# Single hidden state write, four-row input products and a reordered attention in a recurrent-and-transformer kernel

**Profile.** How to read it: one execution, slowest core, us unless ns; L and a number is a source line. 1 busy time by engine, 2 the same in 40 slices (tenths; PEclk the granted TensorE clock), 3 DMA queues, 4 the chain that set the end, 5 groups by cost and what they waited for, 6 DMA issues and landing times.

```text
span 152.0 us, 3843 instructions; the slowest of 8 cores (150.6 to 152.0 us)
## 1 busy us (share of the span) xinstructions
PE 142.6 (94%) x1509; PEld 117.9 (78%) x1509; DVE 92.9 (61%) x366; ACT 82.3 (54%) x225; POOL 19.9 (13%) x40
## 2 busy tenths in 40 slices
PE   6999899999789799999999999999999899999991
PEld 5667567778466478876789999988677678999990
DVE  3147887877778769743238857796277413853711
ACT  3033556675477375747545545856662754564541
POOL 7612000000001300001040141000000104014000
PEclk9999999999999999999999999999999999999998
DMA  5999950000000000000000000000000000000001
GB/s 142 204 299 306 335 192 0 6 0 4 0 4 2 0 0 0 4 0 4 0 0 0 4 0 2 0 4 2 0 0 4 0 0 0 4 0 0 4 0 52
DMA packets 1377, 6.01 MB, mean 40 GB/s; under 512 B 176, under 2 KB 400, under 8 KB 1104
## 3 DMA queue, kind: packets, MB, share of 16 engines
q1 hardware_dynamic: 1200, 5.54, 12.2%
q10 hardware_dynamic: 160, 0.23, 0.7%
HBM read 5.57 MB, written 0.20 MB: 38 GB/s over the span
## 4 chain that ended last, share of the span: by engine, by line
PE 73%; DVE 16%; ACT 5%; issue 3%; POOL 0%; DVEq 0%
PE psum L832 13%; PE psum L515 13%; PE psum L813 5%; PE psum L767 4%; PE psum L817 4%; PE psum L814 4%; DVE i_cell L1074 2%; PE psum L742 2%; PE psum L676 2%; PE psum L680 2%; PE psum L758 2%; ACT cell_tanh L366 2%; PE psum L706 2%; PE psum L751 2%; DVE i_kept L1071 2%
## 5 line engine op out<-in xcount | busy, mean ns | idle before, releaser
L515 PE MATMUL psum<-idle 128*128 128x512 f32 (+1 forms) x113 | 36.5, 446 | 1.2 <-DVE idle L954 1.2
L448 ACT ACTIVATE act_h<-psum,ffn_w 128x256 f32<-128x256 f32 x48 | 22.5, 473 | 18.1 <-PE psum L817 18.1
L832 PE MATMUL psum<-ffn_w,act_h 128*128 128x96 f32 x192 | 27.9, 271 | 0.0
L832 PEld LDWEIGHTS psum<-ffn_w,act_h 128*128 128x128 f32 x192 | 25.0, 191 | 0.1
L515 PEld LDWEIGHTS psum<-idle 128*128 128x128 f32 x113 | 20.7, 205 | 5.0 <-DVE idle L954 1.2
L813 PE MATMUL psum<-xh,w_high 128*128 128x256 f32 x48 | 17.3, 361 | 0.2
L817 PE MATMUL psum<-xl,w_high 128*128 128x256 f32 x48 | 13.8, 288 | 0.0
L310 POOL TENSOR_TENSOR ln_rstd<-ln_var,half_neg 128x2 f32<-128x2 f32 x8 | 5.6, 698 | 61.1 <-DVE ln_var L1136 61.0
L814 PE MATMUL psum<-xh,w_low 128*128 128x256 f32 x48 | 13.5, 280 | 0.0
L416 ACT ACTIVATE neg_high<-psum,const 112x256 fp32r<-112x256 f32 x24 | 9.8, 472 | 4.9 <-PE psum L680 4.8
L431 ACT ACTIVATE probs_T<-psum 128x384 f32<-128x384 f32 x24 | 10.1, 492 | 3.9 <-PE psum L758 3.9
(11 more groups left out here) (177 smaller groups left out, 308.6 us busy)
## 6 DMA issues: line engine op xcount, KB each, us to landing
ffn_w<-in_ffn SPq DMA_DIRECT2D x2, 1544.0 KB, 16.4
att_w<-in_att SPq DMA_DIRECT2D x2, 432.0 KB, 11.9
const<-in_const SPq DMA_DIRECT2D x1, 761.5 KB, 8.4
lstm_w<-in_lstm SPq DMA_DIRECT2D x1, 252.4 KB, 6.9
lstm_w<-in_lstm SPq DMA_DIRECT2D x1, 252.0 KB, 3.8
image<-in_x ACTq DMA_DIRECT2D x1, 192.0 KB, 4.0
out<-out_sb SPq DMA_DIRECT2D x2, 96.0 KB, 1.7
vecs<-in_vecs ACTq DMA_DIRECT2D x1, 34.0 KB, 6.7
```

The source lines that it names most:

```text
L448: nc.scalar.activation(act_h[:, b, i % 3, :], own_bank(b, HIDDEN[i % 2])[:, 0:T], ACT.Gelu, bias=part(ffn_w[l], FFN_AT, "b1")[:, i:i + 1]) ...
L515: mm(bank[at][:, 0:n], idle[:, 0:HALF], idle[:, 0:n], start=True, stop=True)
L832: last = mm(out[:, t, :], act_h[:, b, i % 3, t * HALF:(t + 1) * HALF], part(ffn_w[l], FFN_AT, "w2")[:, i * C:(i + 1) * C], start=False, st ...
```

**Starting point.**

| what | us |
|---|---|
| kernel, median of 3 | 153.68 (153.65 to 162.05) |
| profiled execution | 153.77 |
| its span, slowest core | 152.0 |
| start, 0.00 to 11.70 | 11.70 |
| recurrence, 11.70 to 43.90 | 32.20; PE busy 29.57, DVE 25.99, ACT 17.46 |
| group norm and mix, 43.90 to 51.90 | 8.00; PE 6.93, DVE 6.33 |
| attention 0, 51.90 to 74.50 | 22.60; PE 22.15, DVE 13.78, ACT 14.72 |
| experts 0 and overlapped work, 74.50 to 107.80 | 33.30; PE 33.23 |
| attention 1, 107.80 to 124.00 | 16.20; PE 15.36, DVE 7.93, ACT 9.62 |
| experts 1, 124.00 to 148.30 | 24.30; PE 24.25 |
| end, 148.30 to 152.00 | 3.70; PE 0.62, DVE 0.54, ACT 0.76 |

**Task.**

```python
x = row_lstm(x) + x                  # 16 rows, one after the other:
#   s = conv1d(hidden, w_s2s, 3 taps) + input_conv(x)[row]
#   o, f, i, g = split(sigmoid(s));  c = f*c + i*g;  hidden = o*tanh(c)
#   out = x + w_skip @ hidden + b_skip
x = x + reflect_mix(group_norm(x))   # two 16x16 matrices, each from 16 reflections
t = tokens(x)                        # 256 tokens of 96 channels per image
for layer in (0, 1):
    t = t + attention(layer_norm(t))     # 6 heads of 16, causal
    t = t + experts(layer_norm(t))       # 4 experts 96 -> 384 -> 96, gelu, top 2 kept
```

**Patch.**

- The hidden row is written once. Its three taps become three products each; a second copy of the middle tap's weights, `ws_mid`, is loaded by two more requests. A gate pair of a row has six products instead of four.
- Input products are formed for four rows at a time, one of four parts per row, in banks that alternate every four rows.
- Side work moves: reflections two per row; skip additions in other groups; parts of the weight split and of the bias of the experts go from rows 10 to 15 to row 14, to the group norm and to attention 0. Zero products are counted anew.
- Both attentions are reordered: the shift is transposed ahead of the value projection, the weighted values and the next tokens' transposition come earlier in layer 1, and `neg_high` has three buffers instead of two.
- The third shifted scores of image 1 go to banks of image 0 instead of banks of its first scores.
- The tokens of the experts of image 0 are rounded by VectorE instead of ScalarE.
- The last image leaves in two halves, on two queues.

```diff
-SKIP_ROWS = ((0, 4), (4, 8), (8, 11), (11, 15), (15, 16))
-STAT_ROWS = ((0, 11), (11, 15), (15, 16))
+SKIP_ROWS = ((0, 8), (8, 12), (12, 15), (15, 16))
+ADD_ROWS = (11, 13)
+STAT_ROWS = ((0, 12), (12, 15), (15, 16))
...
+        taps = (ws[:, 0, :, :], ws_mid[:], ws[:, 1, :, :])
...
-        REFL_PLAN = (None, None, None, (0, 3), (3, 6), (6, 8), (8, 10), (10, 12), (12, 14), (14, 16)) + (None,) * 6
+        SHORT_ROWS = (0,) + (1,) * 10 + (0,) * 5
+        IDLE_ROWS = (0,) + (3,) * 7 + (2, 3, 3, 2, 1, 2, 2, 3)
+        REFL_PLAN = (None,) * 3 + tuple((j, j + 2) for j in range(0, H, 2)) + (None,) * 5
...
-        def gf_bank(r): return 2 * (r % 2)
-        def io_bank(r): return 2 * (r % 2) + 1
+        CHUNK = 4
+
+        def gf_bank(r): return 2 * ((r - 1) // CHUNK % 2)
+        def io_bank(r): return gf_bank(r) + 1
+        def gate_cols(r, n=1): return slice((r - 1) % CHUNK * BW, ((r - 1) % CHUNK + n) * BW)
...
+        def shifted_bank(b, j, a):
+            return own_bank(0, HIDDEN[a]) if b and j == NJ - 1 else own_bank(b, SCORES[j][a])
...
+            for rows, source in ((slice(0, FEAT), lstm_d[G1:GM, first:middle]), (slice(FEAT, GM), lstm_d[FEAT:GM, middle:end])):
+                sp.dma_start(ws_mid[rows, :, :].rearrange("p q m -> p (q m)"), source).then_inc(ws_loaded, 16)
...
+                if e >= NJ:
+                    act.wait_ge(qk_done[b], e - NJ + 1)
                 act.wait_ge(qk_mm[b], e + 1)
-                if e >= 2:
-                    act.wait_ge(qk_done[b], e - 1)
...
+                    copy_shift(l, 0)
                     copy_v(l, 0)
-                    copy_shift(l, 0)
...
-                    if l == 0 and h == 1:
+                    if l == 0 and h == 0:
                         copy_heads(l, 0)
                 load_table(2 * l + 2, ACT.Gelu)
-                round_tokens(2 * l + 1, 0)
...
+            for t in range(TB):
+                act.wait_ge(outT_mm, 2 + t)
+                nc.scalar.activation(out_sb[:, B - 1, t * HALF:(t + 1) * HALF], own_bank(B - 1, OUT_LAST[t])[0:C, 0:HALF],
+                                     ACT.Copy).then_inc(outT_copied, 1)
+            act.wait_ge(outT_copied, 1 + TB)
+            act.dma_start(out_d[B - 1][:, HALF:T], out_sb[:, B - 1, HALF:T]).then_inc(stored, 16)
...
+                return bank[at][rows, gate_cols(r, n)].rearrange("m (r b w) -> m b r w", r=n, b=B)
+
+            def input_gates(r, n, pair, tap):
+
+                if r > CHUNK:
+                    pe.wait_ge(o_done, r - CHUNK)
+                x = image[:, :, r:r + n, :]
+                for q in pair:
+                    if tap:
+                        last = mm(gate_out(r, q, n), wi[:, 1, q, :], x, start=True, stop=False, skip_group_check=True)
+                    else:
+                        last = mm(gate_out(r, q, n)[:, :, :, 1:W], wi[:, 0, q, :], x[:, :, :, 0:W - 1], start=False,
+                                  stop=False, skip_group_check=True)
                         if r == 0 and q != G:
                             last.then_inc((gf_mm, gf_mm, i_mm, o_mm)[q], 1)
+
+            INPUT_PARTS = [(pair, tap) for pair in ((G, F), (I, O)) for tap in (1, 0)]
...
                 for pair in ((G, F), (I, O)):
                     if G in pair:
-                        pe.wait_ge(hid_first, r)
                         pe.wait_ge(hid_done, r)
-                    for q in pair:
-                        mm(gate_out(r, q), ws[:, 1, q, :], hid[:, r, :, 2:W + 2], start=False, stop=False,
-                           skip_group_check=True)
-                    for q in pair:
-                        last = mm(gate_out(r, q), ws[:, 0, q, :], hid[:, r, :, 0:W], start=False, stop=True,
-                                  skip_group_check=True)
-                        if q != G:
-                            last.then_inc((gf_mm, gf_mm, i_mm, o_mm)[q], 1)
+                    for tap in range(3):
+                        for q in pair:
+                            last = mm(gate_out(r, q)[:, :, 0, :], taps[tap][:, q, :], hid[:, r, :, tap:tap + W], start=False, stop=tap == 2,
+                                      skip_group_check=True)
+                            if tap == 2 and q != G:
+                                last.then_inc((gf_mm, gf_mm, i_mm, o_mm)[q], 1)
...
-            keep_warm(7, 11)
...
+            for pair, tap in INPUT_PARTS:
+                input_gates(0, 1, pair, tap)
+            keep_warm(7, 4)
+            for pair, tap in INPUT_PARTS:
+                input_gates(1, CHUNK, pair, tap)
+            keep_warm(7, 1)
             pe.wait_ge(hid_zeroed, HID_ZEROS)
             pe.wait_ge(lstm_loaded, 16)
+            pe.wait_ge(ws_loaded, 16 * 2)
...
-                if r + 1 < H:
-                    input_gates(r + 1)
+                ahead = CHUNK * ((r - 1) // CHUNK + 1) + 1
+                if ahead < H:
+                    input_gates(ahead, min(CHUNK, H - ahead), *INPUT_PARTS[(r - 1) % CHUNK])
...
-                if r == 9:
-                    pe.wait_ge(skip_add, 2)
+                if r == 11:
+
+                    pe.wait_ge(refl_step, REFL_STEPS)
                     pe.wait_ge(const_loaded, 16)
+                    for k in range(3):
+                        select_rows(k)
+                if r == 12:
+                    pe.wait_ge(skip_add, 1)
                     transpose_image(0)
-                if r == 10:
-
-                    pe.wait_ge(refl_step, REFL_STEPS)
-                    select_rows(0)
-                    select_rows(1)
-                if r == 11:
-                    select_rows(2)
-                if r == 12:
                     map_sums()
-                if r in (12, 13):
-                    mix(0, 1, (r - 12) * HALF, HALF)
-                if r in (14, 15):
-                    mix(0, 0, (r - 14) * HALF, HALF)
-                if r < 10:
-                    keep_warm(7, 4)
-                elif r < 15:
-                    keep_warm(5, 3)
-                else:
-                    keep_warm(gf_bank(14), 3)
+                if r in (13, 14):
+                    mix(0, 14 - r)
+                at = 7 if r < 11 else 5 if r == 11 else 4 if r < 15 else 0
+                keep_warm(at, IDLE_ROWS[r])
+                keep_warm(at, SHORT_ROWS[r], T)
...
+                of_high(0)
+                if j == 0:
+                    of_high(1)
+                    pe.wait_ge(xl_done[b], 2 * l + 1)
+                of_low(0)
+                if j:
+                    of_high(1)
+                of_low(1).then_inc(qk_mm[b], 1)
...
-                if j == 2:
+                if j == 2 and b == 0:
                     pe.wait_ge(exp_done[b], NH * l + 2)
+                if j == 2 and b:
+                    pe.wait_ge(exp_done[0], NH * (l + 1))
+                    pe.wait_ge(pv_copied[0], l + 1)
...
+                out = [shifted_bank(b, j, a) for a in range(2)]
...
-            keep_warm(3, 6)
+            keep_warm(3, 8)
...
+                    transpose_shift(l, 0)
                     project_v(l, 0)
-                    transpose_shift(l, 0)
...
+                    transpose_pv(l, 0)
                     project_v(l, 1)
-                    transpose_pv(l, 0)
...
+                    weighted_values(l, 0, 0)
                     for j in range(NJ):
                         project_qk(l, 1, j)
-                    weighted_values(l, 0, 0)
...
                     transpose_pv(l, 0)
-                    keep_warm(HIDDEN[0], 1)
                     scores(l, 1, 2)
...
-                keep_warm(HIDDEN[1], 7)
+                keep_warm(TOK, 6)
                 transpose_tokens(2 * l + 1, 0)
+                pe.wait_ge(exp_done[1], NH * (l + 1))
...
+                    transpose_tokens(2 * l + 2, 1)
                     shifted_scores(l + 1, 0, 2)
-                    transpose_tokens(2 * l + 2, 1)
-                    keep_warm(NBANKS + HIDDEN[1], 1)
...
+            for t in range(TB):
+                pe.wait_ge(y_added[B - 1], NE * LAYERS + t)
+                tr(own_bank(B - 1, OUT_LAST[t])[0:C, 0:HALF], last_tok[:, TB * (B - 1) + t, :], ident).then_inc(outT_mm, 1)
...
-                for g in range(len(SKIP_ROWS) - 2):
-                    if SKIP_ROWS[g][1] == r - 1:
-                        add_skip(g)
-                if r == 10:
-                    low_part(0, 0, 0)
-                    dve.wait_ge(setup, SETUP_N)
-                    copy(ones_r[:], ones_r[:].bitcast(F32)).then_inc(b2_done, 1)
-                    dve.wait_ge(const_loaded, 16)
-                    round_b2(0)
+                if r in ADD_ROWS:
+                    add_skip(ADD_ROWS.index(r))
                 if r == 11:
                     low_part(0, 0, 1)
...
                 if r == 13:
-                    low_part(0, 1, 1)
                     separate_sums()
+                if r == 14:
+                    low_part(0, 0, 0)
+                    dve.wait_ge(setup, SETUP_N)
```

(66 more changed lines are left out.)

62 lines of the change are left out of this document (23 added, 39 removed).

**Predicted.** The recurrence was taken as bound by a loop over all engines; 1.4 + 2.6 - 0.35 + 0.6 + 0.7 + 0.2 = 5.15 us, from 153.7 to 148.5. It predicted 148.6 us, range 146.6 to 150.6.

**Effect.** The edit saved 3.7% of the run time.

The kernel takes 148.03 us, the median of 4 runs (147.98 to 150.39), against 153.69 us before; the ratio is 0.9632 with a 95% interval of 0.9610 to 0.9653. In some executions of most kernels here a core or a die runs some per cent longer, which is why the ranges reach so high; ratios and intervals are of the other executions. The profiled execution took 147.98 us with a span of 146.2 us, and its granted clock is 1.00 in every stretch.

What follows compares the result with a forecast made beforehand.

Steps and rivals of the forecast that it cites:

- The second write stands in the loop, and a row of 2.06 us is that loop: Recurrence, light rows: the loop over all engines sets the 2.06 us; the hidden row's second write takes 0.19, 0.22 with start.
- Without the write a row gains about 0.1 us, 1.4 us over 14 rows: Recurrence: removing the second hidden write, less the third tap's delay, saves about 0.1 us per row, 1.4 us over 14 rows.
- The third tap: Recurrence, hidden products: the added tap costs 0.09 us for the first gates and up to 0.18 for the input gate.
- Side work moved out of the rows gives 2.6 us: Recurrence: VectorE side work costs some 3.3 us; most moves to gaps in attention 0 and group norm, giving back 2.6 us.
- The row that waits for the reflected maps: Recurrence: two reflections per row fit, but this row stays long; no size of its own given.
- A weight part ahead of the last skip addition costs 0.35 us: After the recurrence: the lower part put ahead of the last skip addition gives back 0.35 us of the gain.
- Attention 0 gives 0.7 us: Attention 0: with heads copied one exponential earlier, the experts come forward by about 0.7 us.
- Other banks at the end of attention 1 give 0.6 us: End of attention 1: other banks and one zero product fewer bring the experts forward by about 0.6 us.
- The two halves at the end save 0.2 us: Kernel end: the last image leaving in two halves saves 0.2 us.
- The strongest way to the other side: late weights and a lower clock: Recurrence: late small-row requests hold the first hidden product, fewer zero products lower the clock; 154.5 us, no chance of its own.

**Why the prediction was right, and where its terms were not.**

The forecast was 148.6 us and the kernel takes 148.03, from 153.69. The direction, the range and the place (about 4 us from the recurrence, about 1 us from attention) came out. The mechanism it gave for the light rows holds too, but its sum left out two things in the recurrence, and the closeness of the total is in part luck.

- **Main cause.** The recurrence became 4.41 us shorter over its rows 2 to 15 (32.38 to 27.97 us), three quarters of the 5.66 us. Rows with much side work (weight splits, reflections, skip additions) wait less for VectorE; and the loop through the engines from one hidden row to the next lost one of two writes and one of two semaphore waits, while TensorE's own turn, hidden and input products and the zero products that fill its waits, was kept short enough to follow. With VectorE's side work alone put back where it was, the kernel took 150.94 us, 2.91 more. With the input products alone taken row by row again, it took 151.46 us, 3.43 more. With the double write alone back, 148.60 us, 0.57 more. These add up to more than the gain. Of the 3.39 us that the row-by-row inputs cost in the rows, 2.17 are in two rows where TensorE stood still for lack of instructions, which the old kernel did not; and what a part is worth depends on what else is in place.
- **"The second write stands in the loop, and a row of 2.06 us is that loop".** Right. At every one of the 38 starts of a row, on eight cores of the old kernel, at which TensorE had been waiting, it began 0.14 to 0.15 us after the second write, and in the light rows it began 0.15 us after it too. TensorE's own turn in them was shorter: an estimate from its parts is 1.97 us (table below).
- **"Without the write a row gains about 0.1 us, 1.4 us over 14 rows".** The size per row is right where the loop holds the row: 1.97 us with two writes back, and 1.85 us with one write where TensorE's turn leaves room, in the kernel with row-by-row inputs and one zero product fewer. In the new kernel TensorE's turn holds the light rows at 1.90 us, so that they gain only 0.07. Over the fourteen rows the write is worth 0.78 us against the slowest core of the new kernel, and 1.22 against two cores on which row 2 was not held by GpSimd.
- **The second wait, which the sum had at nothing.** The old kernel waited for each of the two writes with a semaphore of its own, and the new one has one write and one wait. With two writes and one wait the light row took 1.97 us instead of 2.06, and the products followed the write by 0.05 us instead of 0.15; all else in the loop took the same time, 1.91 and 1.92 us. That is 0.10 us in each row that the loop holds, about as much as the write gave. The traces show it; no run took out the wait alone.
- **TensorE's turn, which the sum had at nothing too.** The third tap was counted as a delay of the gates, 0.09 to 0.18 us, and not as four products more in TensorE's queue. In the old kernel the single write and single wait alone made the time longer, 154.80 against 153.67 us: TensorE's turn grew to 2.15 us, beyond the loop, which took the gain of the light rows, and on the core looked at 0.70 of the 0.88 us added in the rows stand in one row in which TensorE ran out of instructions. Two parts of the change make room: the input products of four rows at a time (0.33 us per row instead of 0.46), and a last zero product of 256 columns instead of 512 (1.01 us for the four instead of 1.13). The second was not tested alone. TensorE's turn in a light row, in us, from first product to first product:

| kernel | hidden | input | zero | row | products after the write |
|---|---|---|---|---|---|
| before | 0.35 | 0.49 | 1.22, waiting included | 2.06 | 0.15 |
| before, single write | 0.56 | 0.46 | 1.13 | 2.15 | 0.35 |
| after | 0.56 | 0.33 | 1.01 | 1.90 | 0.10 |
| after, write twice again | 0.38 | 0.33 | 1.26, waiting included | 1.97 | 0.05 |
| after, inputs row by row | 0.56 | 0.46 | 1.01 | 2.03 | 0.23 |
| the same, one zero product fewer | 0.56 | 0.46 | 0.83 | 1.85 | 0.05 |

- **What the recurrence adds up to.** Of the 4.41 us, 2.81 are the side work (fourteen rows, put back against not) and 0.78 the write. The 0.82 us left is read as the second wait, less what TensorE's turn and the held row 2 took back. The forecast had 4.0: the write was too large by 0.6 on the slowest core and the wait was missing, and the two misses offset each other.
- **"Side work moved out of the rows gives 2.6 us".** Right: 2.81 us in the rows and 2.91 us in the kernel with it put back. (Fourteen times 2.06 us leave 3.54 us of the rows' 32.38, not 3.3.) Row 14 went from 2.82 to 1.95 us because its weight split and cast end at 36.28 us, ahead of the cell update at 36.31. The row that waits for the reflected maps stayed long, as forecast (2.55 and 2.54 us).
- **"A weight part ahead of the last skip addition costs 0.35 us".** Oversized: the group norm, with the mix and the first tokens, grew by 0.09 us, and both weight parts in it cost 0.14 (8.71 against 8.57 us with the side work put back). The addition had waited for its product anyway: it starts 0.78 us after the start of the last hidden write (39.12 to 39.90) instead of 0.64 (43.67 to 44.31).
- **"Attention 0 gives 0.7 us".** It gave 0.18. Transposing the shift ahead of the value projection and copying the heads one exponential earlier moved the exponentials and weighted values of the first image by 0.3 to 0.4 us, but those of the second hardly: the last weighted values came only 0.07 us earlier (66.65 instead of 71.14 us, in a stretch that starts 4.42 us earlier). One zero product fewer gave 0.23 us; with the tokens rounded by VectorE it takes 0.90 us from the start of their transposition to the first expert product instead of 0.78, which gives back 0.12. The side work moved there takes 0.08 us of it (22.37 us with the side work put back). This split is read from the traces, and no run tested the reordering.
- **"Other banks at the end of attention 1 give 0.6 us".** Right for the stage: with the banks alone put back, its end took 5.98 instead of 5.44 us. On the kernel's median that was 0.26 us, within the intervals, but on every one of the eight cores the stretch from the first experts to the second grew by 0.5 to 0.6 us. The rest of what that stretch gained, 0.84 us in all, was not separated; one zero product fewer is 0.23 us of it by the traces (1.82 to 1.59 us).
- **"The two halves at the end save 0.2 us".** 0.34 us (5.20 to 4.86), untested by a run.
- **"The strongest way to the other side: late weights and a lower clock".** It did not happen in this kernel: the clock stayed at 1.00 and row 1 came 0.10 us earlier on the slowest core. But a lower clock lay close: with input products row by row and one zero product fewer per row, seven of eight cores fell to it and the kernel took 161.75 us; with input products row by row and all zero products, one core did.

**What to carry to other kernels.**

In a loop over several engines two things compete: the chain through the engines, and each engine's own turn, fillers included. Here the chain took 2.06 us and TensorE's turn about 1.97. A single write paid for with more products shortens the first and lengthens the second, so alone it gained nothing and it pays only beside a part that relieves TensorE; add up both before a change. Count the semaphore waits of such a chain as well as its operations: a second wait cost 0.10 us per turn here, half of a write, and was overlooked because it sits in no engine's busy time. Side work between the turns costs only what goes beyond the slack, here the 0.84 us from the end of the hidden write to the next cell update (21.20 to 22.04 us), and the same work cost 0.22 us in later stages where it had cost 2.81. Many small products cost twice: their time, and instructions that must arrive; merge them where the operands are known ahead.

**What the runs showed of the hardware that was not expected.**

- **TensorE can run out of instructions.** In the three runs that kept eight small input products and twelve hidden ones per row, TensorE stood still with nothing to wait for after its product 219 and after its product 347, for 0.37 to 1.93 us, if it got there early: the gaps ended at 15.7 to 17.6 us and at 21.8 to 24.5 us of the span. The kernels before and after reach product 219 at 19.15 and 19.65 us and product 347 at 27.30 and 27.37 us, and have no gap. With fewer zero products, so that the rows ran faster, the gaps became longer. The places are 128 products and 128 weight loads apart, 256 instructions. The trace's DMA packets show what was missing: each of the 26 gaps of 0.3 us or more in the three runs ended 1.3 to 1.6 us after a packet of 16,384 bytes on the queue of TensorE's instructions had landed (for example 21.73 and 23.24 us, with input products row by row). The Trainium skill, in "Runtime: NRT & Kernel Launch", section Instruction fetch mechanics, says that an engine's instructions are refilled in blocks of 16 KiB, 256 instructions, over a queue of its own, and calls the cost of a block's boundary mostly hidden. The distance and the packet's size in these traces agree; that the cost is hidden holds for the kernels before and after, but for core 6 of the latter, where the row with product 219 took 2.16 us instead of 1.91, and not for these three, where it was up to 1.9 us. At that time the weights were still being loaded (DMA share 0.83 to 0.89 up to the gap). The packet ahead of product 219, with the weights loading, began 2.1 to 5.5 us after product 91, one block earlier; the one that follows product 347, with the weights landed or nearly so, began 0.3 to 1.7 us after it (all cores, the kernel with two writes again left out, as it has fewer products per row). So the blocks seem to wait behind the weights; no run moved the weights.
- **The clock fell behind a gap.** After gaps of 1.24 to 1.93 us and with one zero product fewer per row, the granted clock of seven cores went from 1.00 to 0.50 (1.2 GHz instead of 2.4) and stayed there through the rest of the recurrence, which cost these cores 10 to 13 us of span against the eighth core, which kept the clock through a gap of 1.74 us. With input products row by row and no zero product taken out, core 7 fell to 0.50 too, after a gap of 1.88 us, and took 162.3 us against 146.9 to 148.8 of the others. So the gap can do it without fewer zero products; no run had fewer zero products and no gap.
- **GpSimd and VectorE held each other up.** In row 2 of the kernel after, the cell's scan took 0.76 us beside a product on GpSimd on one core, and 0.28 us on another, where the GpSimd product took 0.70 instead of 0.61 us. Timelines of cores 1 and 2:

```profile
12.39 0.61 POOL L318 TENSOR_TENSOR refl_vecs<-vecs,refl_coef 32x256 f32<-32x256 f32 x1
12.40 0.76 DVE L1095 TENSOR_TENSOR_SCAN i_cell<-zero_gf,i_kept 48x64 f32<-48x64 f32 x1
...
12.20 0.70 POOL L318 TENSOR_TENSOR refl_vecs<-vecs,refl_coef 32x256 f32<-32x256 f32 x1
12.21 0.28 DVE L1095 TENSOR_TENSOR_SCAN i_cell<-zero_gf,i_kept 48x64 f32<-48x64 f32 x1
```

  Row 2 takes 2.38 us where the scan is held, on five cores, and 1.91 on core 2; before, the GpSimd product started 0.10 us after the scan and the row took 2.06. The Trainium skill, in "SBUF — State Buffer", section SBUF: two separate sides, states that the two engines share a pair of ports as an exclusive lock, which the first to start holds for its whole instruction. The trace agrees that one holds up the other: on each core one of the two runs at its own length and the other is longer. It does not settle the order, as GpSimd's record starts 0.01 us before the scan's on both cores; and in the kernel before, where GpSimd started 0.10 us after the scan, both ran at their own length (0.61 and 0.28 us).
